# Joining the two aggregate tables in the last stage: half of the row blocks on GpSimd, half on TensorE

**Profiler page.** How to read it: one execution, slowest core, us unless ns; L and a number is a source line. 1 busy time by engine, 2 the same in 40 slices (tenths; PEclk the granted TensorE clock), 3 DMA queues, 4 the chain that set the end, 5 groups by cost and what they waited for, 6 DMA issues and landing times. The chain is left out here.

```text
span 5362.2 us, 76910 instructions
## 1 busy us (share of the span) xinstructions
PE 4673.9 (87%) x23337; PEld 2128.6 (40%) x23337; DVE 3819.5 (71%) x6065; ACT 1496.6 (28%) x3216; POOL 3682.8 (69%) x2051
## 2 busy tenths in 40 slices
PE   4886899999999999999999999999957777786999
PEld 3664222222222222222222222222236767674665
DVE  4885787777777777887777877787834444444887
ACT  4553011111111111111111111111046666654775
POOL 1223777777777777777777777777647777774666
PEclk9777899999999999999999999999977777787999
DMA  6886766676766677666676667766624333436886
GB/s 193 291 292 197 179 172 172 171 171 169 169 172 169 171 170 173 171 169 172 171 171 172 172 169 173 170 170 166 147 51 62 60 63 61 63 47 221 308 309 227
DMA packets 620052, 897.80 MB, mean 167 GB/s; under 512 B 211382, under 2 KB 563297, under 8 KB 619966
## 3 DMA queue, kind: packets, MB, share of 16 engines
q1 hardware_dynamic: 402063, 809.96, 53.4%
q0 software_dynamic: 214400, 85.00, 11.1%
q10 hardware_dynamic: 3503, 1.79, 0.2%
HBM read 653.65 MB, written 241.31 MB: 167 GB/s over the span
## 5 line engine op out<-in xcount | busy, mean ns | idle before, releaser
L819 POOL TENSOR_TENSOR e_duoP<-e_x_v,e_a_v 128x1000 f32<-128x1000 f32 x400 | 1070.7, 2992 | 36.7 <-PE e_ps_u L1017 36.3
L1017 PE MATMUL e_ps_u<-e_duoD,t_w_pair 128*64 128x500 f32 x3200 | 823.5, 616 | 175.8 <-DVE e_duoD L883 172.0
L875 DVE TENSOR_TENSOR e_duoD<-e_x_s,e_a_s 128x1000 f32<-128x1000 f32 x600 | 704.2, 1215 | 163.2 <-PE e_ps_u L1017 155.1
L811 POOL TENSOR_TENSOR e_duoP<-e_x_s,e_a_s 128x1000 f32<-128x1000 f32 x200 | 469.9, 2350 | 426.0 <-PE e_ps_u L1017 383.1
L908 DVE TENSOR_TENSOR e_prod<-e_ps_y,e_a_v 128x1500 f32<-128x1500 f32 x400 | 683.4, 1709 | 94.3 <-PE e_ps_r L1072 90.9
L908 DVE TENSOR_TENSOR e_prod<-e_ps_y,e_x_v 128x1500 f32<-128x1500 f32 x400 | 681.6, 1704 | 0.0
L1017 PE MATMUL e_ps_u<-e_duoP,t_w_pair 128*64 128x500 f32 x2400 | 628.9, 617 | 16.6 <-POOL e_duoP L811 16.1
L834 POOL DMA_INDIRECT x<-e_total,e_put x200 | 462.4, 2312 | 240.2 <-DMA x<-e_total,e_put 113.0
L1061 PE MATMUL e_ps_y<-e_sT,t_w_vec 64*128 64x500 f32 x1600 | 459.2, 663 | 3.5 <-DVE e_prod L908 3.4
L1072 PE MATMUL e_ps_r<-e_prod,t_sum_x 128*32 128x500 f32 x2400 | 445.4, 634 | 9.3 <-DVE e_prod L908 9.3
L1072 PE MATMUL e_ps_r<-e_prod,t_sum_a 128*32 128x500 f32 x2400 | 415.5, 595 | 28.8 <-DVE e_prod L908 28.8
(11 more groups left out here) (200 smaller groups left out, 8117.3 us busy)
## 6 DMA issues: line engine op xcount, KB each, us to landing
e_a_v<-a_v SPq DMA_DIRECT2D x600, 250.0 KB
e_a_s<-a_s SPq DMA_DIRECT2D x400, 250.0 KB
e_x_v<-x_v SPq DMA_DIRECT2D x300, 250.0 KB
e_x_s<-x_s SPq DMA_DIRECT2D x200, 250.0 KB
n_pre<-agg SPq DMA_DIRECT2D x49, 768.0 KB, 6.6
n_odd<-agg_odd SPq DMA_DIRECT2D x49, 768.0 KB, 7.6
agg<-e_zero SPq DMA_DIRECT2D x200, 187.5 KB
agg_odd<-e_zero SPq DMA_DIRECT2D x200, 187.5 KB
```

Source lines behind the costliest of these rows:

```text
L811: nc.gpsimd.tensor_tensor(out[:, :, :], bcast(x_s[:, k, :], 1, 2), a_s[:, 2 * m:2 * m + 2, :], ALU.mult).then_inc(made_p, 1)
L819: nc.gpsimd.tensor_tensor(out[:, :, :], bcast(x_v[:, i, k, :], 1, 2), a_v[:, i, 2 * m:2 * m + 2, :], ALU.mult).then_inc(made_p, 1)
L875: nc.vector.tensor_tensor(out[:, :, :], bcast(x_s[:, k, :], 1, 2), a_s[:, 2 * m:2 * m + 2, :], ALU.mult).then_inc(made_d, 1)
L1017: ins = nc.tensor.matmul(ps_u[half, 0:GE], T["w_pair"][:, first + n, :], x[:, n, :], start=(q == 0), stop=(q == len(BOTH) - 1))
```

**Timings so far.**

| what | value |
|---|---|
| time, median of 3 runs | 5375.58 us (5362.09 to 5384.4) |
| the profiled execution's own time | 5364.0 us |
| its span | 5362.2 us |
| busy over the span | PE 87%, DVE 71%, POOL 69%, ACT 28% |
| last stage, about 4870 us to the end | 49 chunks |

**Task.**

```python
sc_s = s @ sc_ws * a * _inv(S_IN)
sc_v = jnp.einsum('nci,cd->ndi', v, sc_wv) * a[:, :, None] * _inv(V_IN)
...
agg_s = jax.ops.segment_sum(mid_s, edge_dst, num_segments=n) * inv_nn
agg_v = jax.ops.segment_sum(mid_v, edge_dst, num_segments=n) * inv_nn
o_s = agg_s @ lin2_ws * a * _inv(S_MID)
o_v = jnp.einsum('nci,cd->ndi', agg_v, lin2_wv) * a[:, :, None] * _inv(V_MID)
pre_s = sc_s + o_s
pre_v = sc_v + o_v
scalars = jax.nn.silu(pre_s[:, :64])
gates = jax.nn.sigmoid(pre_s[:, 64:96])
gated = gates[:, :, None] * pre_v
return jnp.concatenate([scalars, gated.reshape(n, 3 * V_OUT)], axis=-1)
```

**Patch.** Row blocks 0 and 1 (rows 0 to 3 of a chunk) no longer get the identity product. GpSimd instead adds rows 0 to 3 of `odd` into `pre`, one chunk ahead, behind the scale in its order, and VectorE's add waits for this. Row blocks 2 and 3 keep the identity product. TensorE's wait for the loaded tables moves to the second half. In the same edit two semaphores for each buffer of the second edge stage become one: its readers now wait for both loads.

```diff
@@ -1186,8 +1186,7 @@
 
         starts = [sb(f"e1_starts{b}", [P, TPG], I32) for b in range(GB)]
         put = [sb(f"e1_put{b}", [P, TPG], I32) for b in range(GB)]
-        es_loaded = [sem(f"e1_es_loaded{b}") for b in range(GB)]
-        rows_loaded = [sem(f"e1_rows_loaded{b}") for b in range(GB)]
+        loaded = [sem(f"e1_loaded{b}") for b in range(GB)]
         gathered = [sem(f"e1_gathered{b}") for b in range(GB)]
         added = [sem(f"e1_added_{n}") for n in ("even", "odd")]
         (starts_copied, put_copied, stats_done, var_done, std_done, rstd_done, shift_done, h1_done, ea_done, same_made,
@@ -1214,9 +1213,9 @@
                         sp.wait_ge(es_turned, g - GB + 1)
                         sp.wait_ge(same_made, g - GB + 1)
                     sp.dma_start(es[b][:, :, :].rearrange("p t c -> p (t c)"),
-                                 es_v[:, bass.ds(g * (TPG * 64), TPG * 64)]).then_inc(es_loaded[b], 16)
+                                 es_v[:, bass.ds(g * (TPG * 64), TPG * 64)]).then_inc(loaded[b], 16)
                     sp.dma_start(rows[b][:, :, :].rearrange("p t q -> p (t q)"),
-                                 W["dst_rows"][bass.ds(g * (TPG * P), TPG * P)].partition_broadcast(NP)).then_inc(rows_loaded[b], 16)
+                                 W["dst_rows"][bass.ds(g * (TPG * P), TPG * P)].partition_broadcast(NP)).then_inc(loaded[b], 16)
 
                 in_turns(sp, NGR, GB, (load, 5, NGR))
 
@@ -1290,7 +1289,7 @@
 
                 def compare(turn, b):
                     g = GB * turn + b
-                    dve.wait_ge(rows_loaded[b], 16 * (turn + 1))
+                    dve.wait_ge(loaded[b], 32 * (turn + 1))
                     if reused(turn):
 
                         dve.wait_ge(sums_turned, g - GB + 1)
@@ -1442,7 +1441,7 @@
 
                 def turn_es(turn, b):
                     g = GB * turn + b
-                    pe.wait_ge(es_loaded[b], 16 * (turn + 1))
+                    pe.wait_ge(loaded[b], 32 * (turn + 1))
 
                     wait_for(pe, sums_copied, g - 3, NGR)
                     pe.wait_ge(es_copied, g)
@@ -1640,7 +1639,7 @@
 
                 def add(turn, b):
                     c = CB * turn + b
-                    dve.wait_ge(agg_loaded[b], 32 * (turn + 1))
+                    dve.wait_ge(tables_joined, c + 1)
                     for q in range(4):
                         dve.wait_ge(sc_made, 4 * c + q + 1)
                         r = slice(2 * q, 2 * q + 2)
@@ -1682,7 +1681,14 @@
                     waits_alone(pool, T)
                     nc.gpsimd.tensor_copy(ends[b % 2][:, :, :], ht[b][:, :, 2 * S0:D]).then_inc(ends_copied, 1)
 
-                in_turns(pool, NCH, CB, (residual, -1, NCH), (copy_ends, 2, NCH), (scale, 0, NCH))
+                def join_tables(turn, b):
+
+                    c = CB * turn + b
+                    pool.wait_ge(agg_loaded[b], 32 * (turn + 1))
+                    nc.gpsimd.tensor_tensor(pre[b][:, 0:4, :], pre[b][:, 0:4, :], odd[b][:, 0:4, :],
+                                            ALU.add).then_inc(tables_joined, 1)
+
+                in_turns(pool, NCH, CB, (residual, -1, NCH), (copy_ends, 2, NCH), (scale, 0, NCH), (join_tables, 1, NCH))
 
             @block.scalar
             def _(act):
@@ -1739,7 +1745,7 @@
                 def contract(turn, b, h):
                     c = CB * turn + b
                     pe.wait_ge(hT_copied, 2 * c + h + 1)
-                    if h == 0:
+                    if h == 1:
                         pe.wait_ge(agg_loaded[b], 32 * (turn + 1))
                     for q in (2 * h, 2 * h + 1):
 
@@ -1749,13 +1755,15 @@
                             nc.tensor.matmul(ps_o[q][0:NP, r * AGW:(r + 1) * AGW], hT[b % 2][h][:, m:m + NP],
                                              T["w_sc"][:, :], start=(r == 0), stop=False)
                         ends = slice(q % 2 * 2 * VE, (q % 2 + 1) * 2 * VE)
-                        nc.tensor.matmul(ps_o[q][0:NP, 0:2 * AGW].rearrange("p (r d) -> p r d", r=2)[:, :, 96:AGW],
-                                         hT_end[b % 2][h][ends, :],
-                                         T["w_sc_end"][ends, :].rearrange("p (r d) -> p r d", r=2),
-                                         start=False, stop=False)
-                        nc.tensor.matmul(ps_o[q][0:NP, 0:2 * AGW], T["ident"][:, :],
-                                         odd[b][:, 2 * q:2 * q + 2, :].rearrange("p r d -> p (r d)"),
-                                         start=False, stop=True).then_inc(sc_made, 1)
+                        ins = nc.tensor.matmul(ps_o[q][0:NP, 0:2 * AGW].rearrange("p (r d) -> p r d", r=2)[:, :, 96:AGW],
+                                               hT_end[b % 2][h][ends, :],
+                                               T["w_sc_end"][ends, :].rearrange("p (r d) -> p r d", r=2),
+                                               start=False, stop=(q < 2))
+                        if q >= 2:
+                            ins = nc.tensor.matmul(ps_o[q][0:NP, 0:2 * AGW], T["ident"][:, :],
+                                                   odd[b][:, 2 * q:2 * q + 2, :].rearrange("p r d -> p (r d)"),
+                                                   start=False, stop=True)
+                        ins.then_inc(sc_made, 1)
 
                 in_turns(pe, NCH, CB, (lambda turn, b: turn_h(turn, b, 0), 1, NCH), (lambda turn, b: contract(turn, b, 0), 0, NCH),
                          (lambda turn, b: turn_h(turn, b, 1), 1, NCH), (lambda turn, b: contract(turn, b, 1), 0, NCH))
```

More of the change, by code:

```diff
@@ L1572, in stage_nodes1 @@
         (stats_done, var_done, std_done, rstd_done, shift_done, h_done, hT_made, hT_copied, sc_made, pre_added,
-         pre_scaled, gate_done, gated, summed, normalised, ends_copied) = (sem("n1_" + n) for n in (
+         pre_scaled, gate_done, gated, summed, normalised, ends_copied, tables_joined) = (sem("n1_" + n) for n in (
              "stats_done", "var_done", "std_done", "rstd_done", "shift_done", "h_done", "hT_made", "hT_copied",
-             "sc_made", "pre_added", "pre_scaled", "gate_done", "gated", "summed", "normalised", "ends_copied"))
+             "sc_made", "pre_added", "pre_scaled", "gate_done", "gated", "summed", "normalised", "ends_copied", "tables_joined"))
         with nc.Block() as block:
```

**Outcome.** The edit cost 0.96% of the run time.

| | before | after |
|---|---|---|
| time, median of 6 runs each | 5377.52 us | 5425.03 us |
| ratio, 95% interval | | 1.0096 (1.0068 to 1.0125) |
| span of the profiled execution | 5362.2 us | 5419.1 us |
| first to last residual add of the last stage | 4908.45 to 5356.18: 447.7 us | 4906.56 to 5413.04: 506.5 us |
| mean of its 48 chunk periods | 9.33 us | 10.55 us |

The kernel is about 48 us slower. The two profiles reach the last stage's first residual add within 2 us of each other, and 58.8 us of difference arise behind it. So all that follows is about the last stage. The merged semaphore acts in the stage before it. From GpSimd's first copy of the gather indices (`e_starts`) in that stage to the last stage's first residual add, the profile of before takes 974.7 us, and the six profiles with the merged semaphore take 969.0 to 986.6 us.

What follows compares the result with a forecast made beforehand. TensorE was taken to bound the last stage at 9.36 us a chunk. A gain of 0.75 us in some 46 of 49 chunks takes 35 us off 5375.58, predicting 5341 us, range 5322 to 5372.

Steps and rivals of the forecast that it cites:

- TensorE's share: Last stage: without two identity products, each 0.75 us, TensorE's chunk falls by 1.5 us, from 9.36 to 7.86 us.
- a chain over two chunks: Last stage: copied ends release TensorE's transposes, then VectorE's adds and next gate; gives back 1.5 us over two chunks.
- The step that failed: Last stage: GpSimd's new add should hide in the 3.18 us for which GpSimd waits for VectorE's gate product.
- A term mis-sized: Last stage: one GpSimd add of 128x768 a chunk, estimated from scale and residual add at 1.4 to 1.6 us.
- the ring: Last stage: loop through GpSimd's scale, sigmoid, gate product, residual add and copy of the ends, 9.03 us or less.
- The way to the other side: Last stage: TensorE, unsaturated, loses full clock; at 0.8 its chunk takes 9.8 us, kernel about 5395 us; slower: chance 0.09.

**Why the prediction was wrong.**

**The main cause.** The GpSimd add of 128x768 was put into the time in which GpSimd had waited, but that was the time in which VectorE had instructions to do that didn't run beside the add. VectorE waited for the add, and GpSimd then waited for VectorE. Without this add, and with the identity products still gone, the kernel took 0.9894 of the time of before; with it 1.0096. In the last stage, from first to last residual add: 447.7 us before, 414.0 us without the add, 466.0 us with the add and the clock held up by fillers, 506.5 us after. So the removal gave back 33.7 us, the add cost 52.0 us at the full clock, and the clock that went down with it another 40.5 us.

**Where TensorE's share was right.** The prediction took 1.5 us off TensorE's chunk, and named a chain over two chunks as the next limit (copied ends, TensorE's products, VectorE's adds, gate product, residual add), 8.6 us a chunk and 35 us in all. Without the add the period was 8.63 us and the stage 33.7 us shorter, and the engines waited at the joints of that chain, chunk by chunk: GpSimd's residual add 2.9 us for the gate product, TensorE 0.6 us for the copied ends, VectorE's last add 0.8 us for TensorE. This part held.

**The step that failed: the prediction let the add stand in the 3.18 us for which GpSimd waits for VectorE's gate product, and hide there.** The add did fit into GpSimd's own wait, but it was priced on GpSimd alone. What VectorE does in those 3.18 us wasn't asked. It makes four normalises (`tensor_scalar` on rows 0 to 3), then two gate products. The normalises were held up until the add was over, and the gate products came behind them. From the end of the scale to the residual add then passed about 4.09 us, 1.81 for the add and 2.28 behind it, where GpSimd had waited for 3.18. The normalises went from 367 to 787 ns; in one chunk the second one took 1.85 us and ended 0.10 us after the add. Written in a form that also sums the row (and leaves out the product with the reciprocal deviation), they ran beside the add in 0.37 us, and the stage took 435.2 us. Of the 52.0 us, 30.8 (466.0 - 435.2) are then the normalises. The other 21.2 (435.2 - 414.0) are put down to the first gate product, which took 1.42 us in that run in place of 0.68; no run took away its wait alone, so this part is argued. The usual period of after, 9.79 us, is the turn scale, add, rest of the normalises and gate products, residual add, copy of the ends.

The Trainium skill has the rule behind it, in SBUF - State Buffer, section "Who interferes with whom": VectorE's second port pair is GpSimd's only one, an instruction holds it whole, and whichever comes later blocks; a tensor_scalar in its two-port mode needs it, the form that writes its accumulator does not, and two inputs in SBUF contend with a GpSimd instruction that reads SBUF. The traces agree: 787 against 374 ns mean for the two forms, and 1.42 us for the gate product begun beside the add against 0.68 for one begun behind it. VectorE's add of a block from PSUM, one input in SBUF, took 0.56 us beside GpSimd's residual add (at 5149.31 in after) and 0.56 us with GpSimd idle (at 5151.32).

**A term mis-sized.** The add was estimated at 1.4 to 1.6 us and took 1.82. As VectorE waited for the end of the add, the add's length counted in the ring; what the 0.2 to 0.4 us too little are worth by themselves was not measured.

**The way to the other side was half right.** It was said that TensorE might lose its full clock and that the kernel would then end at 5395 us, about 20 us above before. The clock did fall, to 0.88 in the mean, and cost 40.5 us. But the reason given, that TensorE would be less full, isn't sufficient: without the add it was busy for 93 of 100 us at 1.00, and with the other normalise for 88.7 at 1.00. What differs is its waits for the copied ends: 0.6 us in the mean (22.1 us over 37) without the add and 1.0 us (37.4 over 36) with the other normalise, both at a clock of 1.00; 1.9 us (56.0 over 29), up to 2.6, in after. There the clock fell 14 times to its low level of 1.2 GHz in the stage, each time at or within about 3 us of the end of such a wait, of which there were 33. The rule that activity releases the clock is the Trainium skill's, in TensorE: Matmul & The Clock Gate, "What's actually happening"; the fillers agree with it, since with 1.5 us of unread products in each wait the clock was 1.00 and the 14 long chunks, 41 us together, were gone. The length of a single wait doesn't settle it, as one wait of 2.58 us had the low level behind it and another of 2.58 us had not. What does was not separated.

**What stays open.** Without the add the whole kernel gained more (37 to 77 us by the interval) than its last stage shows (33.7). With the fillers the medians moved less than the stage (23.7 against 41 us), the two intervals overlapping. The stages ahead vary by tens of microseconds between profiles; what of this is chance wasn't separated. The merged semaphore wasn't tested alone.

**What to carry to other kernels.**

An idle stretch of GpSimd isn't free time until VectorE's instructions in the same stretch have been read. Here the tensor_scalar from SBUF to SBUF and the product with two SBUF inputs waited for a GpSimd add, while the form that also sums the row, and the add with one input in PSUM, went on. When GpSimd waits for VectorE, ask what VectorE does meanwhile. If it is of the kind that waits, the add belongs in the sum of the ring and not in the gap.

When work is taken off a saturated TensorE, look at how long its new waits are as well as at its busy share: here a stage with mean waits of 1.0 us a chunk kept its clock, and one with mean waits of 1.9 us lost it again and again, which cost 40.5 us on top of the 52.0 us of the add.

**What the runs showed that was not expected.**

- Work that nobody reads made the stage faster: eight more matmul instructions a chunk, and 466.0 us in place of 506.5.
- At 160 elements the form of the normalise that also sums the row is hardly dearer: 374 ns mean beside the add against 357 undisturbed for the plain form, one every 0.30 us against one every 0.27. It isn't a replacement as it stands, since it left out the product with the reciprocal deviation.
- GpSimd's time for an element wasn't the same in its three operations: 2.37 ns for the add of two tables (1817 ns for 768), 2.09 for the residual add (2675 for 1280), 1.80 for the scale, whose second input is one column repeated (2768 for 1536). Their sizes differ as well as their operands, so which of the two sets it is open.
